# Moving the one-off blocks of a group to other chunks in the orders of four engines (adaptive-norm transformer layer, float32)

## The chip, the cores and the metric

One Trainium2 chip, one core of it. The metric is the device time of one execution in microseconds (us). The kernel before was run three times: 781.99, 783.02 and 783.76 us, median 783.02. The engines are TensorE (PE for its matmuls, PEld for its weight loads), VectorE (DVE), ScalarE (ACT), GpSimd (POOL) and SyncE (SP, which only issues DMAs). Each runs its own list of instructions in order; they meet at semaphores.

## The reference, cut to what matters

```
# x: 8 x 1024 x 256; D = 256, 16 heads of 16, feed-forward width 1024
mod = silu(c) @ wmod                     # sa, ca, ga, sb, cb, gb for each batch
h = layernorm(x) * (1 + ca) + sa
q, k, v = elu(h Wq + bq) + 1, elu(h Wk + bk) + 1, h Wv + bv
kv = k^T v            (per head);   k_sum = sum of k over the rows
out = (q kv) / (q . k_sum + 1e-6)
x = x + ga * (out Wo + bo)
h = layernorm(x) * (1 + cb) + sb
hid = h W1 + b1
act = relu(hid + g_f * sin(theta + 0.1 * hid))      # g_f: a factor for each feature
x = x + gb * (act W2 + b2)
```

## The kernel before, in words

The 8192 rows are cut into 16 groups of 512 rows, two to a batch. Linear attention needs the whole batch's k-v sums before any row of it can go on, so the kernel works on three groups at once. After a prologue of some 110 us that brings groups 0 to 3 through the projections, there are 16 *windows*, one for each group G. Window G does

- the feed-forward part of group G in eight *chunks* f = 0 to 7 of 128 features (`ffn_up`, `ffn_down`),
- the attention output and the second normalisation of group J = G+1 (`transpose_q`, `attention_out` in two halves, `add_x`, `stats_b`, `rstd_b`, `apply_b`, `transpose_h`, `h2_high`, `h2_low`),
- the first normalisation and the q, k, v projections of group H = G+4 (`stats_a`, `rstd_a`, `apply_a`, `transpose_a`, `hT_high`, `hT_low`, four times `project`, `negative_part`, `positive_part`, `exps`, `add_exp_k`, `add_exp_q`, `copy_v`, `sum_kv`), the last three of these for the group before it, H-1,
- q times the k sums and its normaliser for group J+1 (`q_times_ksum`, `normaliser`, `q_scale`).

Once in a batch, in the window of its first half (g = 0), the k-v sums of the next batch are read, transposed and multiplied by Wo (`read_kv`, `turn_kv`, `copy_prep`, `m_products`; `gate_m` follows in the window of g = 1). The windows of groups 0 to 11 have all of this. Those of 12 to 15 have no group H left (`do_a` is false), and there `late` = 1 puts the blocks of J one chunk later; window 12 still has the end of the projections (`do_kv`), window 15 has the feed-forward part alone.

A chunk c of the feed-forward part goes through the engines like this: PE `ffn_up` (6 matmuls of 512 columns into bank U[f%2]), ACT `turns`, DVE `fraction`, ACT `sine`, DVE `add_sine`, POOL `add_bias`, ACT `act_high`, DVE `act_low`, PE `ffn_down` (12 matmuls of 256 columns). It is staggered: in chunk c PE does `ffn_up(c)` and `ffn_down(c-3)`, DVE `add_sine(c-1)`, `fraction(c)` and `act_low(c-2)`, ACT `turns(c)`, `act_high(c-2)` and `sine(c)`, POOL `add_bias(c-1)`. `ffn_up(c)` waits for `add_sine(c-2)`, which frees its bank; `ffn_down` waits for `act_low`. In chunk 3 `ffn_down` begins a new group: it first fills both Y banks with the bias rows (L1166), and for that waits for `gate_out` (L886) to have read the old ones.

The order is written out by hand. In each engine's `window` function a loop over f calls the three or four steps above and, between them, the one-off blocks under `if f == ...`. The place of a call in the text and its f give the place in that engine's list; there is no planner and no due time. Every block starts with its waits. Those that matter here:

- `project(H, 0)` and `project(H, 1)` write the banks Q[0] and Q[1]; before that these hold the attention output (first half, Q[0]), the transposes of `transpose_q`, `transpose_a` and `transpose_h`; bank V holds the second half of the attention output and the values. `take(bank)` waits until the last user is read out.
- `negative_part(H, 0)` (L495) overwrites `er`, so it waits for `add_exp_q(H-1)`, first pair (L388), and for `add_exp_k`.
- `positive_part` (L782, L784) waits for `negative_part` of the same rows and frees the Q bank.
- `apply_a` (L765) waits for `rstd_a` on POOL (L361, L363), that for `stats_a` (L752, L757). `apply_b` (L848) waits for `rstd_b` (L370, L372), that for both `stats_b` (L835, L840).
- `turn_kv` (L1083) waits for `read_kv` (L792, L796, L800), `copy_prep` (L520) for `turn_kv`, and in a window of g = 0 `q_times_ksum` (L220) for `copy_prep`.
- `normaliser` (L815 to L822) waits for all of `q_times_ksum`, `q_scale` (L226) for `normaliser`, `transpose_q` (L1108) of the next window for `q_scale`.

Of the kernel before, what the change touches and what calls it, by code (L numbers as in the profile page):

```python
# [37 lines left out]
def adaln_block(nc, x, Wq, bq, Wk, bk, Wv, bv, Wo, bo, W1, b1, theta, w_re, w_im, W2, b2, c, wmod, out):  # L38
# [24 lines left out]
    with ctx:  # L63
# [267 lines left out]
        def _(gp):  # L331
# [98 lines left out]
            def window(b, g, do_a, do_b, do_kv):  # L430
# [32 lines left out]
        def _(act):  # L463
# [132 lines left out]
            def window(b, g, do_a, do_b, do_kv):  # L596
# [4 lines left out]
                for f in range(FC):  # L601
                    c = C + f

                    if f == 0 and do_kv:
                        negative_part(H - 1, 3)
                    if f == 7 and do_a:
                        negative_part(H, 2)
                    turns(c, f)
                    if f == 1 and do_kv:
                        exps(H - 1, 0)  # L610
                    if not (first and f < 2):
                        act_high(c - 2, (f - 2) % FC, first and f < 4)
                    if f == 0 and do_kv:
                        copy_v(H - 1, 1)
                    if f == 6 and do_a:
                        negative_part(H, 1)
                    if f == 6 and do_a:
                        copy_v(H, 0)
# [4 lines left out]
                    if f == 3 and do_a:  # L623
                        hT_high(H, 0, g)
                        hT_high(H, 1, g)
                    if f == late and do_b:
                        copy_qT(J, 0)
                        copy_qT(J, 1)
                    if f == 4 + late and do_b:
                        h2_high(J, 0, 1 - g)  # L630
                        h2_high(J, 1, 1 - g)
                    sine(c, f)
                    if f == 5 and g == 0 and not is_last(b):
                        copy_prep(b + 1, J)
# [7 lines left out]
        def _(dve):  # L642
# [306 lines left out]
            def window(b, g, do_a, do_b, do_kv):  # L949
# [7 lines left out]
                for f in range(FC):  # L957
# [3 lines left out]
                    if f == 2 + late and do_b:  # L961
                        add_x(J, 0, bj, gj)
                    if f == 4 and do_a:
                        hT_low(H, 0, g)
                        hT_low(H, 1, g)
                    if f == 4 + late and do_b:
                        apply_b(J, bj, gj)
                    if f == 0 and g == 1 and not is_last(b):
# [3 lines left out]
                    fraction(c, f)  # L972
                    if not (first and f < 2):
                        act_low(c - 2, (f - 2) % FC)
                    if f == 2 and not first:
                        gate_out(G - 1, before[0])
                    if f == 0 and do_a:
                        stats_a(H, bh, g)
                    if f == 3 + late and do_b:
                        stats_b(J, 1, bj, gj)  # L980
                    if f == 1 and do_a:
                        apply_a(H, bh, g)
                    if f == 6 and do_a:
                        positive_part(H, 1, bh, g)
                    if f == 2 + late and do_b:
                        add_x(J, 1, bj, gj)
                    if f == 2 + late and do_b:
                        stats_b(J, 0, bj, gj)
                    if f == 5 and do_a:
                        positive_part(H, 0, bh, g)  # L990
                    if f == 7 and do_b and do_next(b, g):
                        normaliser(J + 1)
                    if f == 4 and g == 0 and not is_last(b):
                        read_kv(b + 1)
                    if f == 4 + late and do_b:
                        h2_low(J, 0, 1 - g)
                        h2_low(J, 1, 1 - g)
                    if f == 7 and do_a:
                        positive_part(H, 2, bh, g)

# [8 lines left out]
        def _(pe):  # L1009
# [235 lines left out]
            def window(b, g, do_a, do_b, do_kv):  # L1245
# [6 lines left out]
                for f in range(FC):  # L1252
                    c = C + f
                    ffn_up(c, G, g, f)
                    if f == 4 and do_kv:
                        sum_kv(H - 1, 1)
                    if f == 2 + late and do_b:
                        attention_out(J, 1, bj)
                    if f == 6 and do_a:
# [9 lines left out]
                    if f == 5 and g == 0 and not is_last(b):  # L1269
                        turn_kv(b + 1)  # L1270
                    if f == 6 and do_a:
                        project(H, 2, bh)
                    if f == 3 and do_a:
                        transpose_a(H)
                    if f == 2 and do_kv:
                        sum_kv(H - 1, 0)
                    if f == 5 and do_a:
                        project(H, 0, bh)
# [35 lines left out]
```

## Time and profile before

| | |
|---|---|
| median of three runs | 783.02 us |
| the profiled execution: its own time, its span | 784.22 us, 782.4 us |
| PE busy | 717.6 us (92%) |
| DVE, ACT, POOL busy | 599.8, 432.8, 352.8 us |
| first window begins near | 110 us |
| a pair of full windows (g = 1 and g = 0) | 89.3 us |
| mean granted clock of TensorE | 0.974 |

The span runs from the first to the last instruction. A matmul's end in the trace is modelled: in a gapless stream each one starts about 0.16 us before the one ahead of it is shown to end, so gaps of PE are read from starts.

### The profile page before, as it was taken

How to read it: one execution, taken by the hardware profiler on the slowest of the kernel's cores; microseconds unless marked ns; L12 is line 12 of the kernel's file. 1: busy time of each engine (PE TensorE's matmuls, PEld its weight loads, DVE VectorE, ACT ScalarE, POOL GpSimd, SP SyncE). 2: the span in 40 equal slices, each digit the busy share in tenths (PEclk: the TensorE clock that was granted, in tenths of full speed). 3: DMA queues.
4: the chain of work that ended last, by engine and by line, in shares of the span. 5: the costliest groups of instructions: out<-in, count | busy, mean ns of one | idle time of the engine just before them, and what ended most of it. 6: DMA issues, size and time to landing. Idle time of an engine off the chain costs nothing.

```text
span 782.4 us, 11842 instructions
## 1 busy us (share of the span) xinstructions
PE 717.6 (92%) x4267; PEld 625.1 (80%) x4267; DVE 599.8 (77%) x1184; ACT 432.8 (55%) x682; POOL 352.8 (45%) x454
## 2 busy tenths in 40 slices
PE   6898888999999999999999999999989999889895
PEld 4577767888879787888888888888879788788785
DVE  4764688786887969786896968787796966978774
ACT  1333446565657566475756556475756656546463
POOL 3043424454553636345453635456444554635332
PEclk9979889999999999999999999999999999999999
DMA  5350000000020002000020001100000000000000
GB/s 191 110 185 0 15 1 1 13 29 1 8 81 15 28 1 88 1 27 15 1 89 14 28 1 44 46 15 28 0 35 15 28 1 35 1 28 1 34 28 28
DMA packets 9933, 25.60 MB, mean 33 GB/s; under 512 B 1026, under 2 KB 6222, under 8 KB 8852
## 3 DMA queue, kind: packets, MB, share of 16 engines
q1 hardware_dynamic: 9740, 24.81, 8.8%
q8 instruction: 34, 0.56, 0.3%
q14 instruction: 23, 0.19, 0.1%
q10 hardware_dynamic: 136, 0.05, 0.0%
HBM read 16.38 MB, written 8.48 MB: 32 GB/s over the span
## 4 chain that ended last, share of the span: by engine, by line
PE 52%; DVE 28%; issue 8%; ACT 5%; POOL 4%; DMA 1%; SPq 0%; POOLq 0%; ACTq 0%; DVEq 0%
PE U L1012 5%; PE U L1014 5%; PE U L1013 5%; DVE xn_a L765 4%; PE Y L1012 4%; DVE xn_b L848 4%; PE Y L1013 4%; PE Y L1014 4%; PE Q L1012 4%; DVE a_lo L875 3%; PE Q L1013 3%; PE Q L1014 3%; DVE wk L862 3%; DVE st_b L835 2%; ACT L501 2%
## 5 line engine op out<-in xcount | busy, mean ns | idle before, releaser
L1012 PE MATMUL Y<-w_hi,a_hi 128*128 128x256 f32 x512 | 149.5, 292 | 2.4 <-DVE a_lo L875 2.4
L1013 PE MATMUL Y<-w_lo,a_hi 128*128 128x256 f32 x512 | 144.6, 282 | 0.0
L1014 PE MATMUL Y<-w_hi,a_lo 128*128 128x256 f32 x512 | 144.6, 282 | 0.0
L405 POOL TENSOR_SCALAR wk<-wk,cst 128x512 f32<-128x512 f32 x128 | 89.5, 700 | 121.5 <-DVE wk L869 121.5
L862 DVE SCALAR_TENSOR_TENSOR wk<-U,nt 128x512 f32<-128x512 f32 x128 | 87.9, 686 | 72.7 <-ACT nt L546 72.0
L546 ACT ACTIVATE nt<-U,cst 128x512 int32<-128x512 f32 x128 | 87.9, 686 | 86.0 <-PE U L1014 84.3
L875 DVE SCALAR_TENSOR_TENSOR a_lo<-wk,a_hi 128x512 fp32r<-128x512 f32 x128 | 110.3, 862 | 29.2 <-ACT a_hi L560 29.2
L1012 PE MATMUL U<-h_hi,w_hi 128*128 128x512 f32 x256 | 110.2, 431 | 4.2 <-DVE wk L869 2.3
L552 ACT ACTIVATE wk<-wk,cst 128x512 f32<-128x512 f32 x128 | 92.3, 721 | 31.5 <-DVE wk L862 31.4
L869 DVE SCALAR_TENSOR_TENSOR wk<-wk,gcoef,U 128x512 f32<-128x512 f32 x128 | 93.9, 733 | 16.6 <-ACT wk L552 16.4
L1012 PEld LDWEIGHTS Y<-w_hi,a_hi 128*128 128x128 f32 x512 | 97.0, 189 | 7.5 <-DVE a_lo L875 3.4
L1014 PE MATMUL U<-h_hi,w_lo 128*128 128x512 f32 x256 | 102.4, 400 | 0.0
L1013 PE MATMUL U<-h_lo,w_hi 128*128 128x512 f32 x256 | 102.2, 399 | 0.0
L1013 PEld LDWEIGHTS Y<-w_lo,a_hi 128*128 128x128 f32 x512 | 96.7, 189 | 3.9
L495 ACT ACTIVATE er<-Q 128x512 f32<-128x512 f32 x64 | 37.9, 597 | 111.4 <-PE Q L1052 85.7
L1014 PEld LDWEIGHTS Y<-w_hi,a_lo 128*128 128x128 f32 x512 | 96.8, 189 | 0.0
L560 ACT ACTIVATE a_hi<-wk 128x512 fp32r<-128x512 f32 x128 | 79.7, 622 | 21.5 <-POOL wk L405 21.5
L380 POOL TENSOR_TENSOR kf<-kf,er 128x512 f32<-128x512 f32 x32 | 44.7, 1400 | 76.6 <-ACT er L501 76.1
L226 POOL TENSOR_TENSOR qp<-q_ring,rno 128x256 f32<-128x256 f32 x60 | 36.5, 639 | 83.4 <-DVE rno L822 83.4
L413 POOL TENSOR_TENSOR xr<-zv,xr 128x256 f32<-128x256 f32 x64 | 45.9, 750 | 32.5 <-DVE zv L886 32.5
L1012 PEld LDWEIGHTS U<-h_hi,w_hi 128*128 128x128 f32 x256 | 49.3, 192 | 13.3 <-DVE wk L869 5.1
L1014 PEld LDWEIGHTS U<-h_hi,w_lo 128*128 128x128 f32 x256 | 49.0, 192 | 11.3
(184 smaller groups left out, 1534.2 us busy)
## 6 DMA issues: line engine op xcount, KB each, us to landing
xr<-in_L_attn_x SPq DMA_DIRECT2D x8, 1024.0 KB, 5.7
out<-xr SPq DMA_DIRECT2D x16, 512.0 KB, 2.6
stage<-in_L_ffn_W SPq DMA_DIRECT2D x2, 1024.0 KB, 6.3
q_ring<-in_L_wmod SPq DMA_DIRECT2D x1, 1536.0 KB, 6.4
ga_b<-full_rows SPq DMA_DIRECT2D x8, 128.0 KB, 2.7
bv_b<-full_rows SPq DMA_DIRECT2D x8, 128.0 KB, 3.0
gb_b<-full_rows SPq DMA_DIRECT2D x8, 128.0 KB, 2.9
stage<-in_L_attn_Wq SPq DMA_DIRECT2D x1, 256.0 KB, 9.1
```

The lines of the kernel that those rows point to most:

```text
L380: gp.tensor_tensor(kf[:, t, :], kf[:, t, :], er[:, t, D:QK], ALU.add).then_inc(k_s, 1)
L405: gp.tensor_scalar(wk[:, f % 4, :], wk[:, f % 4, :], 1.0, cst[:, c // FC // GPB, FC + f:FC + f + 1], ALU.mult, ALU.add).then_inc(tb_s, 1)
L413: gp.tensor_tensor(place, zv[:, t, :], place, ALU.add).then_inc(y_out, 1)
L546: act.activation(turns_i[:, f % 2, :], U[f % 2][:, :], ACT.Identity, scale=0.1 / TURN, bias=cst[:, c // FC // GPB, f:f + 1]).then_inc(y_s, 1)
L552: act.activation(wk[:, f % 4, :], wk[:, f % 4, :], ACT.Sin, scale=SIN_SCALE, bias=cst[:, c // FC // GPB, 2 * FC + f:2 * FC + f + 1]).then_ ...
L560: act.activation(a_hi[:, f % 2, :], wk[:, f % 4, :], ACT.Relu).then_inc(ahi_s, 1)
L862: dve.scalar_tensor_tensor(out=wk[:, f % 4, :], in0=U[f % 2][:, :], scalar=0.1 / TURN, in1=turns_i[:, f % 2, :], op0=ALU.mult, op1=ALU.sub ...
L869: dve.scalar_tensor_tensor(out=wk[:, f % 4, :], in0=wk[:, f % 4, :], scalar=gcoef[:, f:f + 1], in1=U[f % 2][:, :], op0=ALU.mult, op1=ALU.a ...
L875: dve.scalar_tensor_tensor(out=a_lo[:, f % 2, :], in0=wk[:, f % 4, :], scalar=0.0, in1=a_hi[:, f % 2, :].bitcast(F32), op0=ALU.max, op1=AL ...
L1012: pe.matmul(out, a[0], b[0], start=first, stop=False)
L1013: pe.matmul(out, a[0], b[1], start=False, stop=False)
L1014: return pe.matmul(out, a[1], b[0], start=False, stop=last)
```

## The change

Nothing is computed differently and no instruction is added or removed. One-off blocks move to another chunk, or to another place within a chunk, in the lists of PE, DVE, ACT and POOL. SP's list stays. For a full window (`late` = 0), with the blocks in the order of the new text:

| f | PE after | DVE after | ACT after | POOL after |
|---|---|---|---|---|
| 0 | up, down, transpose_q | positive_part(H-1,3), gate_m, add_sine, fraction, act_low, stats_a | negative_part(H-1,3), copy_v(H-1,1), turns, act_high, copy_qT 0, 1, sine | add_bias |
| 1 | up, down, attention_out 0, 1 | apply_a, add_sine, fraction, act_low, add_x 0, stats_b 0 | exps 0, turns, act_high, exps 1, sine | rstd_a, add_bias |
| 2 | up, down, transpose_a | add_sine, fraction, gate_out, act_low, add_x 1 | turns, act_high, sine | add_exp_k, add_bias |
| 3 | up, down (bias rows), sum_kv 0, 1 | hT_low 0, stats_b 1, add_sine, fraction, act_low | hT_high 0, 1, turns, act_high, sine | residual, rstd_b, add_bias |
| 4 | up, down, transpose_h | hT_low 1, apply_b, add_sine, fraction, read_kv, act_low | turns, act_high, h2_high 0, sine | add_bias |
| 5 | up, turn_kv, down, project 0, 1 | h2_low 0, 1, add_sine, fraction, act_low | h2_high 1, turns, copy_prep, act_high, negative_part 0, 1, sine | add_bias |
| 6 | up, down, m_products, project 2 | positive_part 0, add_sine, fraction, act_low, positive_part 1, normaliser | copy_v 0, turns, act_high, sine | q_times_ksum, add_exp_q, add_bias |
| 7 | up, down, project 3 | add_sine, fraction, act_low, positive_part 2 | negative_part 2, turns, act_high, sine | add_bias, q_scale |

Before, these stood elsewhere: PE `attention_out 1` ahead of `ffn_down` in f = 2, `sum_kv 0` in f = 2 and `sum_kv 1` in f = 4 ahead of `ffn_down`, `transpose_a` in f = 3, `turn_kv` behind `ffn_down` in f = 5, `project 1` ahead of `ffn_down` in f = 6, `m_products` in f = 7. DVE `apply_a` at the end of f = 1, `add_x 0` at the head and `add_x 1`, `stats_b 0` at the end of f = 2, `stats_b 1` at the end of f = 3, both `hT_low` in f = 4, `read_kv` and both `h2_low` at the end of f = 4, `normaliser` in f = 7, `gate_out` behind `act_low`. ACT both `hT_high` behind `act_high` in f = 3, both `h2_high` in f = 4, `copy_prep` at the end of f = 5, `negative_part 1` in f = 6. POOL `rstd_a` at the end of f = 0, `add_exp_k` in f = 1, `add_exp_q` behind `add_bias` in f = 4, `q_times_ksum` behind `add_bias` in f = 5. The core of the diff (POOL, PE, and what moves on DVE and ACT):

```diff
@@ gpsimd window
+                    if f == 6 and do_b and do_next(b, g):
+                        q_times_ksum(J + 1, b + 1, g)
-                    if f == 1 and do_kv:
+                    if f == 2 and do_kv:
                         add_exp_k(H - 1)
+                    if f == 1 and do_a:
+                        rstd_a(H)
+                    if f == 6 and do_kv:
+                        add_exp_q(H - 1, b + LEAD - 1 if g == 0 else b + LEAD, 1 - g)
...
-                    if f == 0 and do_a:
-                        rstd_a(H)
-                    if f == 5 and do_b and do_next(b, g):
-                        q_times_ksum(J + 1, b + 1, g)
-                    if f == 4 and do_kv:
-                        add_exp_q(H - 1, b + LEAD - 1 if g == 0 else b + LEAD, 1 - g)
@@ scalar window
+                    if f == 5 + late and do_b:
+                        h2_high(J, 1, 1 - g)
...
+                    if f == 4 + late and do_b:
+                        h2_high(J, 0, 1 - g)
...
+                    if f == 5 and do_a:
+                        negative_part(H, 1)
@@ vector window
+                    if f == 1 and do_a:
+                        apply_a(H, bh, g)
...
+                    if f == 3 + late and do_b:
+                        stats_b(J, 1, bj, gj)
...
+                    if f == 4 and g == 0 and not is_last(b):
+                        read_kv(b + 1)
                     if not (first and f < 2):
                         act_low(c - 2, (f - 2) % FC)
...
+                    if f == 1 + late and do_b:
+                        add_x(J, 0, bj, gj)
+                    if f == 1 + late and do_b:
+                        stats_b(J, 0, bj, gj)
@@ tensor window
                     ffn_up(c, G, g, f)
-                    if f == 4 and do_kv:
-                        sum_kv(H - 1, 1)
-                    if f == 2 + late and do_b:
-                        attention_out(J, 1, bj)
-                    if f == 6 and do_a:
-                        project(H, 1, bh)
-                    if f == 7 and g == 0 and not is_last(b):
-                        m_products(b + 1)
+                    if f == 5 and g == 0 and not is_last(b):
+                        turn_kv(b + 1)
                     if not (first and f < 3):
                         ffn_down(c - 3, G - (f < 3), (f - 3) % FC)
+                    if f == 5 and do_a:
+                        project(H, 0, bh)
+                    if f == 5 and do_a:
+                        project(H, 1, bh)
...
+                    if f == 3 and do_kv:
+                        sum_kv(H - 1, 0)
...
+                    if f == 2 and do_a:
                         transpose_a(H)
...
+                    if f == 1 + late and do_b:
+                        attention_out(J, 1, bj)
+                    if f == 3 and do_kv:
+                        sum_kv(H - 1, 1)
```

## Rows read from the trace of the kernel before

**Rows 1.** The page: busy time of each engine, and the chain by engine.
```profile
PE 717.6 (92%) x4267; PEld 625.1 (80%) x4267; DVE 599.8 (77%) x1184; ACT 432.8 (55%) x682; POOL 352.8 (45%) x454
...
PE 52%; DVE 28%; issue 8%; ACT 5%; POOL 4%; DMA 1%; SPq 0%; POOLq 0%; ACTq 0%; DVEq 0%
```

**Rows 2.** Waits of PE, whole span: who waits for whom, us, times, longest.
```profile
PE Q L1139 <- DVE xn_b L848: 15.5, 15, 2.3
PE Y L1166 <- DVE zv L886: 11.1, 12, 1.0
PE KV L1083 <- DVE kvm L800: 6.5, 6, 1.1
...
PE Y L1012 <- DVE a_lo L875: 2.4, 3, 1.5
```

**Rows 3.** Busy time of stretches: length, each engine (instructions), clock, DMA, GB/s.
```profile
334.35:377.59 43.24, 41.49 (x260) 36.79 (x258) 34.49 (x67) 26.65 (x43) 22.02 (x28) 1.00 0.05 17
377.59:423.67 46.08, 43.30 (x269) 38.33 (x268) 38.30 (x76) 27.14 (x44) 22.11 (x28) 1.00 0.12 41
...
704.00:709.00 5.00, 5.00 (x23) 4.52 (x24) 4.14 (x7) 2.85 (x5) 4.30 (x6) 0.66 0.00 0
```

**Rows 4.** Timeline of PE in window g = 1: start, length, line, [idle before, releaser].
```profile
337.50 1.89 PE L1127 MATMUL Q<-mg,qT 128*128 128x256 f32 x8
...
347.65 0.70 PE L1166 MATMUL Y<-b_rows,ones_r 128*128 128x512 f32 x2 [0.96 <-DVE zv L886]
...
355.14 1.09 PE L1139 MATMUL Q<-ident,xn_b 128*128 128x128 f32 x8 [0.79 <-DVE xn_b L848]
...
355.99 0.48 PE L1012 MATMUL U<-h_hi,w_hi 128*128 128x512 f32 x1
...
357.48 0.28 PE L1012 MATMUL Y<-w_hi,a_hi 128*128 128x256 f32 x1
...
358.90 0.39 PE L1012 MATMUL Q<-wqkv_hi,hT_hi 128*128 128x512 f32 x1
...
361.23 0.39 PE L1012 MATMUL U<-h_hi,w_hi 128*128 128x512 f32 x1
```

**Rows 5.** Timeline of DVE, the same window.
```profile
334.26 1.40 DVE L752 BATCH_NORM_STATS2 st_a<-xr 128x6 f32<-128x256 f32 x4
...
339.73 1.37 DVE L875 SCALAR_TENSOR_TENSOR a_lo<-wk,a_hi 128x512 fp32r<-128x512 f32 x1 [2.29 <-ACT a_hi L560]
341.02 2.70 DVE L765 TENSOR_SCALAR xn_a<-xr,mv_a,rs_a 128x256 f32<-128x256 f32 x4
...
344.24 0.73 DVE L869 SCALAR_TENSOR_TENSOR wk<-wk,gcoef,U 128x512 f32<-128x512 f32 x1
344.90 0.68 DVE L862 SCALAR_TENSOR_TENSOR wk<-U,nt 128x512 f32<-128x512 f32 x1
...
346.23 1.27 DVE L886 TENSOR_TENSOR zv<-Y,gb_b 128x512 f32<-128x512 f32 x2
...
364.14 0.68 DVE L875 SCALAR_TENSOR_TENSOR a_lo<-wk,a_hi 128x512 fp32r<-128x512 f32 x1
```

**Rows 6.** Timeline of POOL, the same window.
```profile
336.44 1.02 POOL L363 TENSOR_TENSOR rs_a<-ve_a,expo 128x4 f32<-128x4 f32 x1
...
347.59 2.82 POOL L413 TENSOR_TENSOR xr<-zv,xr 128x256 f32<-128x256 f32 x4 [1.82 <-DVE zv L886]
...
356.50 2.98 POOL L388 TENSOR_TENSOR q_ring<-q_ring,er 128x512 f32<-128x512 f32 x2
...
360.12 3.29 POOL L220 TENSOR_TENSOR qp<-q_ring,kvT_ks 128x256 f32<-128x256 f32 x4
```

**Rows 7.** Timeline of ACT, the same window; last its waits for `add_exp_q`.
```profile
355.84 1.27 ACT L536 ACTIVATE h_hi<-Q,cst 128x512 fp32r<-128x512 f32 x2 [1.19 <-PE Q L1139]
356.99 0.72 ACT L552 ACTIVATE wk<-wk,cst 128x512 f32<-128x512 f32 x1
...
ACT er L495 <- POOL q_ring L388: 4.4, 2, 2.9
```

More of the change, by code:

```diff
@@ L602, in window @@
                     c = C + f
+                    if f == 5 + late and do_b:
+                        h2_high(J, 1, 1 - g)
                     if f == 0 and do_kv:
                         negative_part(H - 1, 3)
+                    if f == 6 and do_a:
+                        copy_v(H, 0)
+                    if f == 0 and do_kv:
+                        copy_v(H - 1, 1)
+                    if f == 3 and do_a:
+                        hT_high(H, 0, g)
+                    if f == 3 and do_a:
+                        hT_high(H, 1, g)
+                    if f == 1 and do_kv:
+                        exps(H - 1, 0)
                     if f == 7 and do_a:
@@ L608, in window @@
                     turns(c, f)
-                    if f == 1 and do_kv:
-                        exps(H - 1, 0)
+                    if f == 5 and g == 0 and not is_last(b):
+                        copy_prep(b + 1, J)
                     if not (first and f < 2):
                         act_high(c - 2, (f - 2) % FC, first and f < 4)
-                    if f == 0 and do_kv:
-                        copy_v(H - 1, 1)
-                    if f == 6 and do_a:
-                        negative_part(H, 1)
-                    if f == 6 and do_a:
-                        copy_v(H, 0)
+                    if f == 4 + late and do_b:
+                        h2_high(J, 0, 1 - g)
+                    if f == late and do_b:
+                        copy_qT(J, 0)
                     if f == 1 and do_kv:
@@ L972, in window @@
                     fraction(c, f)
+                    if f == 2 and not first:
+                        gate_out(G - 1, before[0])
+                    if f == 4 and g == 0 and not is_last(b):
+                        read_kv(b + 1)
                     if not (first and f < 2):
                         act_low(c - 2, (f - 2) % FC)
-                    if f == 2 and not first:
-                        gate_out(G - 1, before[0])
+                    if f == 2 + late and do_b:
+                        add_x(J, 1, bj, gj)
+                    if f == 6 and do_a:
+                        positive_part(H, 1, bh, g)
                     if f == 0 and do_a:
                         stats_a(H, bh, g)
[L979 to L997, printed above, removed]
                     if f == 7 and do_a:
                         positive_part(H, 2, bh, g)
+                    if f == 6 and do_b and do_next(b, g):
+                        normaliser(J + 1)
+                    if f == 1 + late and do_b:
+                        add_x(J, 0, bj, gj)
+                    if f == 1 + late and do_b:
+                        stats_b(J, 0, bj, gj)
             windows(window)
@@ L1268, in window @@
                         attention_out(J, 0, bj)
-                    if f == 5 and g == 0 and not is_last(b):
-                        turn_kv(b + 1)
+                    if f == 6 and g == 0 and not is_last(b):
+                        m_products(b + 1)
+                    if f == 3 and do_kv:
+                        sum_kv(H - 1, 0)
                     if f == 6 and do_a:
                         project(H, 2, bh)
-                    if f == 3 and do_a:
+                    if f == 2 and do_a:
                         transpose_a(H)
[L1275 to L1278, printed above, removed]
+                    if f == 1 + late and do_b:
+                        attention_out(J, 1, bj)
+                    if f == 3 and do_kv:
+                        sum_kv(H - 1, 1)
                     if f == 4 + late and do_b:
```

22 lines of the change are left out of this document (9 added, 13 removed).

## The prediction

> **What bounds the kernel now.** I read the page's busy times and chain first [rows 1]: PE is busy 92% of the span and holds 52% of the chain, DVE 28%. So PE is nearly the bound, and the most that an order can give back is PE's standing still. The second view is PE's waits [rows 2]. Behind the prologue three of them recur in nearly every window: `transpose_h` for `apply_b` (15.5 us, 15 times), the bias rows of `ffn_down` for `gate_out` (11.1 us, 12 times), `turn_kv` for `read_kv` (6.5 us, 6 times). A matmul that need not wait starts 0.16 us before the one ahead is shown to end, so each stall costs 0.16 us more than its row: 17.9, 13.0 and 7.5 us. The third view is the table of stretches [rows 3]: a window of g = 1 takes 43.24 us, one of g = 0 46.08, at full clock; near the end, in the windows without projections, the clock falls to 0.66 over 5 us, twice, and each time right behind a long stall of `transpose_h` (up to 2.3 us, rows 2).
>
> The timelines tell why PE stands still [rows 4 to 6]. The stalls lie in chunks 2 to 5, where PE has little beside the feed-forward part and DVE works without a break; in chunks 5 to 7 PE has the four projections and DVE and ACT wait for it. DVE is also slower there than it need be: `apply_a` took 2.70 us and an `act_low` 1.37 while POOL ran `add_exp_k`; an `act_low` with POOL quiet took 0.68 [rows 5].
>
> **The change, part by part.** No instruction is added, so the sum is over waits. I follow one full window through its new order with durations of rows 4 to 7. PE's steps from start to start [rows 4]: `transpose_h` 0.85 (taken for every transpose), `ffn_up` 1.49 behind a transpose and 1.38 otherwise, `ffn_down` 1.42, `project` 2.33.
>
> *Chunk 4, `transpose_h`.* `stats_b` 0 and 1 are now done in chunks 1 and 3 and `rstd_b` (1.02 us for its power, as `rstd_a` in rows 6) is over before `apply_b` begins at the head of chunk 4. `apply_b` no longer waits and has no POOL work beside it, because the next `add_bias` waits for the `add_sine` behind it: 1.4 us instead of 1.76. On PE two `sum_kv` and an `ffn_down` more lie ahead of `transpose_h`; I get xn_b some 0.3 us before PE asks for it in a full window, and 0.5 us before in a late one, where `stats_b 1` moves from the end of chunk 4 to its head. All 15 stalls go: **-17.9 us**. If `rstd_b` were late after all, half of it stays: -9.
>
> *Chunk 3, the bias rows.* `gate_out` cannot start before `ffn_down` of chunk 2 ends. From the start of `ffn_up(2)` that is 1.49 + 1.42 + 0.16 = 3.1 us, then `gate_out` 1.27 and `act_low` 0.68, or up to 1.37 because `residual` (2.82 us on POOL) starts beside it: 5.1 to 5.8 us with hops. PE gets there after up, down, `transpose_a` and up, 1.49 + 1.42 + 0.85 + 1.49 = 5.25 us. So a stall of 0 to 0.5 us stays even when DVE is on time. DVE late is the other bound: if `add_sine(0)` is what lets `ffn_up(2)` go, DVE has act_low 1.37, `add_x` 0.68 (as a fraction), `stats_b` 1.0 (half of `stats_a` and its ends), two more steps 1.41, `gate_out` 1.27 and act_low 1.37 to do, 7.1 us, and with the fraction between them 7.8; less 0.08 us of overlap at each of 8 steps it is 7.1, a stall of 1.8. In my walk `fraction(0)` ends 3.0 us into the window (`ffn_up(0)` 1.4, `turns` 0.72, `fraction` 0.68, hops), `act_low` at 3.6, `stats_a` at 5.4 (1.40 and its four short ends), POOL's `rstd_a` at 6.8; `apply_a` waits for that at the head of chunk 1 and takes 1.4, `add_sine(0)` ends at 8.9. PE comes to `ffn_up(2)` after 1.38 + 1.42 + 0.85 + 1.49 + 1.42 and two halves of `attention_out` of some 1.8 us each [rows 4], at 10.2: 1.2 us to spare. I take the value nearer to that, 0.4 us, for 11 windows, against 1.11 now: **-7.8 us**, with ends of -12.2 (no stall) and +7.6 (1.8 each).
>
> The Trainium skill has a rule on this in "SBUF — State Buffer", section "Who interferes with whom": a VectorE instruction with two SBUF inputs and a GpSimd one that reads SBUF take turns at a shared port, and whichever was issued first keeps it for the whole instruction. The rows agree as far as they go (0.68 against 1.37 us, rows 5). By that rule `act_low`, queued behind `gate_out`, might get there before `residual` and keep its 0.68 us; the stall would then be nil and the sum 4 us lower. I keep the 0.4.
>
> *Chunk 5, `turn_kv`.* `read_kv` moves ahead of `act_low`, and `add_exp_q`, beside which its parts ran, leaves for chunk 6. `turn_kv` is asked for earlier too, before `ffn_down`. I get 0.2 us of stall for 1.25: **-6.3 us** for six, with ends of 0 and -7.5.
>
> *Chunks 5 and 6, the new wait.* `add_exp_q` now follows `q_times_ksum` on POOL, and ACT's `negative_part(H, 0)` waits for its first pair. From the start of `transpose_h`: `h2_high` ready at 1.4, `sine(4)` 2.0, second `h2_high` 2.6, `h2_low` 3.4, `add_sine(4)` 4.0, `add_bias(4)` 4.8, `q_times_ksum` 3.29 us to 8.1, half of `add_exp_q` 1.49 to 9.5, `negative_part` 0.6 to 10.1, `positive_part` 0.8 to 10.9 [rows 6, 7]. PE needs the bank for `project(H, 2)` after 0.85 + 1.49 + 1.42 + 2 x 2.33 + 1.38 + 1.42 = 11.2 us. So ACT stands still for 4 to 6 us in every window, and behind `negative_part` on its queue stand `negative_part 1`, `sine(5)`, `copy_v 0` and chunk 6, but PE has the two projections to do meanwhile. Cost **0**, by a margin of 0.35 us in windows of g = 1 and about 1.8 in those of g = 0 (`turn_kv` and `m_products` lie between there). With the cover gone each us is paid in 6 or 12 windows. Before, this wait was 4.4 us in the whole run [rows 7].
>
> *Chunks 6 and 7.* `normaliser` comes a chunk sooner, `q_scale` ends 1 to 2 us before `transpose_q` needs it, `add_sine(6)` about 1.8 us before the next `ffn_up(0)`: 0.
>
> *Late windows.* Window 12 loses the 1.5 us that an `ffn_down` waited for `act_low` behind the exponentials [rows 2]: **-1.4**, since `exps 0` now runs ahead of `turns(1)`. The fallen clock costs 0.34 x 5 = 1.7 us, twice [rows 3]; with the stalls ahead of it gone I let it go: **-3.4** (0 if it falls anyway). `h2_low 1` now stands before `add_sine(5)` in chunk 6 there: +0.4 each, **+1.2**.
>
> *Both halves of `attention_out` together* spare one change from float32 matmuls to the other kind; the first matmul behind such a change took 0.48 us against 0.39 [rows 4]. At 0.09 to twice that in 15 windows: **-1** (0 to -2.9). For small stalls of 0.1 to 0.2 us that such a walk overlooks I add **+1** (0 to +6).
>
> Sum: -17.9 - 7.8 - 6.3 - 1.4 - 3.4 + 1.2 - 1 + 1 = -35.6 us. Against the profiled execution's 784.2 us (1.8 us outside its span) this is 748.6; that execution lies 1.2 us above the median of the runs shown, so the predicted median is **747.4 us**.
>
> **The rivals.** *DVE stays late in chunks 1 to 3.* The wait of `apply_a` for POOL's power, now ahead of `add_sine(0)` on DVE, holds up `ffn_up(2)` and all that follows, and the bias rows stall 1.8 us in each of 11 windows: 0.7 x 11 = 7.6 lost where I count 7.8 won, 15.4 us more: 763 us. For it: DVE has no pause from chunk 0 to chunk 4 in my walk. Against it: `apply_a` and `read_kv` get rid of POOL beside them.
>
> *PE never waits in a full window.* The stall of 0.4 us and that of `turn_kv` vanish and the pairing gives its 2.9 us: 747.4 - 4.4 - 1.2 - 1.9 = 740 us. For it: the margins elsewhere are a few tenths, on either side.
>
> *The two POOL blocks become the bound* (slower). `q_times_ksum` and half of `add_exp_q` take 4.8 us on the way to `project(H, 2)`. Were they to take twice that, as `act_low` did beside POOL [rows 5], PE would stand still 4.4 us in six windows and 3.0 in the other six: 747.4 + 44 = 792 us, slower than before. It decides at 4.8 + 0.35 us; the whole gain is eaten from about 4.1 us more than the rows say. Against it: DVE has little to do while POOL is at it (its next work waits for ACT).
>
> *Nothing gained.* The stalls may only change place, because DVE's work between chunks 1 and 4 is the same in sum; time 782 to 784. Against it: in chunks 5 to 7 PE sets the pace before, DVE and ACT wait there, and the blocks move towards that.
>
> **How the numbers follow.** Chances: my forecast (742 to 757 us) 0.60, DVE late (757 to 775) 0.22, PE never waiting 0.08, nothing gained 0.04, POOL the bound 0.06. The likeliest is 747.4. The range takes in the forecast, most of the third case and the lower half of the second: 739 to 767. A measurement here tells 0.2% (1.6 us) from no change. Faster by more than that: 0.60 + 0.22 + 0.08 = 0.90; within it 0.04; slower 0.06.
>
> **What would show it.** Right: the row of `transpose_h` waiting for xn_b is gone from PE's waits, that of the bias rows is under 5 us, that of `turn_kv` near 1; stretches of about 41.5 and 42.9 us for the two windows; four xn_a in 1.4 us; a new ACT wait for `add_exp_q` of 50 us or more that nobody on PE follows; no stretch of low clock near the end. Wrong: PE waiting at Q[0] for `positive_part` in chunk 6 (POOL the bound), or at `ffn_up(2)`, `ffn_up(3)` and the bias rows for DVE.

## The result and the profile after

The changed kernel takes 733.0 us (median of four runs, 731.4 to 736.4) against 782.5 us: a ratio of 0.938, 95% interval 0.934 to 0.942. The forecast was 747.4 us with a range of 739 to 767: right in sign, 14 us too little in size. The profiled execution took 731.41 us with a span of 729.6. Lines of VectorE's part stand 2 lower in the text of the new kernel, those of TensorE's part 4.

The page after (busy time of each engine, and the chain by engine) answers to [rows 1]:

```profile
PE 697.8 (96%) x4267; PEld 617.3 (85%) x4267; DVE 558.3 (77%) x1184; ACT 430.1 (59%) x682; POOL 362.7 (50%) x454
...
PE 84%; DVE 7%; issue 3%; ACT 2%; POOL 1%; DMA 1%; SPq 0%; POOLq 0%; ACTq 0%; DVEq 0%
```

The instruction counts are the same. PE holds 84% of the chain where it held 52%. DVE's work became shorter by 41.5 us without losing an instruction: by instruction, `apply_a` (by 14.3 us), `act_low` (14.2), `read_kv` (9.2) and `apply_b` (6.8) became shorter, which before ran in part beside POOL's products (`apply_a` below: 1.38 us where it was 2.70).

Of the three rows of [rows 2] that recurred, the one of `transpose_h` has no counterpart behind the prologue; of the other two one small stall each is left, in the last windows. Two rows are new: 1.5 us at `transpose_q` of the first window, and at `ffn_up` 0.55 us in the first window and 0.9 and 0.7 us at the heads of windows 13 and 14 (PE's waits, us, times, longest):

```profile
PE U L1016 <- DVE wk L871: 2.2, 3, 0.9
...
PE Q L1112 <- DVE kf L786: 1.5, 1, 1.5
...
PE Y L1170 <- DVE a_lo L877: 0.6, 1, 0.6
PE KV L1087 <- DVE kvm L802: 0.2, 1, 0.2
```

The table of stretches for a window of g = 1, one of g = 0 and the late windows 12 to 14 answers to [rows 3] (length, then busy time of PE, PEld, DVE, ACT, POOL, clock, DMA share, GB/s):

```profile
309.26:349.96 40.70, 40.70 (x258) 36.76 (x257) 32.61 (x68) 26.38 (x43) 21.69 (x27) 1.00 0.06 20
349.96:392.20 42.24, 42.24 (x269) 38.14 (x267) 33.08 (x73) 27.05 (x44) 23.52 (x30) 1.00 0.11 42
...
598.81:633.07 34.26, 32.96 (x208) 28.91 (x207) 26.89 (x52) 22.74 (x36) 19.51 (x25) 1.00 0.05 20
633.07:663.19 30.12, 29.27 (x180) 26.18 (x181) 25.80 (x47) 17.53 (x28) 17.14 (x23) 1.00 0.05 19
663.19:692.44 29.25, 29.10 (x181) 26.18 (x181) 24.15 (x43) 17.53 (x28) 14.05 (x19) 1.00 0.06 23
```

In the eleven full windows behind the first PE's busy time is the whole stretch: no row shows it standing still. They were forecast at 41.5 and 42.9 us, and were 43.2 and 46.1.

Timelines of the second of these windows around the bias rows, of DVE, POOL and PE (start, length, line, operation, [idle before, releaser]), answer to [rows 4 to 6]:

```profile
356.71 1.38 DVE L767 TENSOR_SCALAR xn_a<-xr,mv_a,rs_a 128x256 f32<-128x256 f32 x4 [1.42 <-POOL rs_a L363]
358.01 0.74 DVE L871 SCALAR_TENSOR_TENSOR wk<-wk,gcoef,U 128x512 f32<-128x512 f32 x1
...
360.00 0.68 DVE L830 TENSOR_TENSOR xr<-Q,xr 128x512 f32<-128x512 f32 x1
...
363.42 1.29 DVE L888 TENSOR_TENSOR zv<-Y,gb_b 128x512 f32<-128x512 f32 x2
364.63 0.68 DVE L877 SCALAR_TENSOR_TENSOR a_lo<-wk,a_hi 128x512 fp32r<-128x512 f32 x1
```
```profile
359.50 2.97 POOL L380 TENSOR_TENSOR kf<-kf,er 128x512 f32<-128x512 f32 x2
...
364.79 3.19 POOL L413 TENSOR_TENSOR xr<-zv,xr 128x256 f32<-128x256 f32 x4 [1.47 <-DVE zv L888]
```
```profile
365.26 0.40 PE L1018 MATMUL U<-h_hi,w_lo 128*128 128x512 f32 x1
365.50 0.62 PE L1170 MATMUL Y<-b_rows,ones_r 128*128 128x512 f32 x2
365.96 0.28 PE L1016 MATMUL Y<-w_hi,a_hi 128*128 128x256 f32 x1
```

`act_low` begins 0.16 us before `residual` and takes 0.68 us; `residual` takes 3.19 us instead of 2.82. The bias rows follow the matmul ahead of them after 0.24 us, which is PE's own pace.

ScalarE's new wait for `add_exp_q` is there as foretold, 5.7 us in each of twelve windows where [rows 7] have two such waits, and no row of PE follows it. The row names no releaser, but each of the twelve ends 0.08 us after the first product of `add_exp_q`:

```profile
ACT er L495 <- issue: 67.9, 12, 5.7
```

### The profile page after: what moved, and what is told of

Read it like the earlier page. It is cut to its first block, busy times and chain, and to the rows that moved or that the text cites. A ratio compares the mean times of both kernels' runs of the same rounds, so it can differ in the third digit from the quotient of the medians.

```text
span 729.6 us, 11842 instructions
## 1 busy us (share of the span) xinstructions
PE 697.8 (96%) x4267; PEld 617.3 (85%) x4267; DVE 558.3 (77%) x1184; ACT 430.1 (59%) x682; POOL 362.7 (50%) x454
## 4 chain that ended last, share of the span: by engine, by line
PE 84%; DVE 7%; issue 3%; ACT 2%; POOL 1%; DMA 1%; SPq 0%; POOLq 0%; ACTq 0%; DVEq 0%
PE Y L1016 8%; PE Y L1018 8%; PE Y L1017 8%; PE U L1016 8%; PE U L1018 7%; PE U L1017 7%; PE Q L1016 4%; PE Q L1017 4%; PE Q L1018 4%; PE KV L1077 3%; PE V L1131 3%; PE Q L1131 3%; PE V L1016 2%; PE V L1018 2%; PE V L1017 2%
## 5 line engine op out<-in xcount | busy, mean ns | idle before, releaser
L405 POOL TENSOR_SCALAR wk<-wk,cst 128x512 f32<-128x512 f32 x128 | 91.6, 716 | 212.6 <-DVE wk L871 210.7
L1016 PE MATMUL Y<-w_hi,a_hi 128*128 128x256 f32 x512 | 145.5, 284 | 1.1 <-DVE a_lo L877 0.9
L871 DVE SCALAR_TENSOR_TENSOR wk<-wk,gcoef,U 128x512 f32<-128x512 f32 x128 | 93.2, 728 | 12.7 <-ACT wk L552 12.3
L1017 PE MATMUL U<-h_lo,w_hi 128*128 128x512 f32 x256 | 100.7, 394 | 0.0
L877 DVE SCALAR_TENSOR_TENSOR a_lo<-wk,a_hi 128x512 fp32r<-128x512 f32 x128 | 96.0, 750 | 1.3 <-ACT a_hi L560 1.3
L784 DVE TENSOR_SCALAR q_ring<-Q 128x256 f32<-128x256 f32 x64 | 26.8, 419 | 74.2 <-ACT er L495 70.2
L380 POOL TENSOR_TENSOR kf<-kf,er 128x512 f32<-128x512 f32 x32 | 47.5, 1503 | 49.1 <-ACT er L501 48.5
L413 POOL TENSOR_TENSOR xr<-zv,xr 128x256 f32<-128x256 f32 x64 | 51.1, 829 | 26.5 <-DVE zv L888 26.5
```

Of the source, the lines that this page charges most:

```text
L380: gp.tensor_tensor(kf[:, t, :], kf[:, t, :], er[:, t, D:QK], ALU.add).then_inc(k_s, 1)
L405: gp.tensor_scalar(wk[:, f % 4, :], wk[:, f % 4, :], 1.0, cst[:, c // FC // GPB, FC + f:FC + f + 1], ALU.mult, ALU.add).then_inc(tb_s, 1)
L413: gp.tensor_tensor(place, zv[:, t, :], place, ALU.add).then_inc(y_out, 1)
L871: dve.scalar_tensor_tensor(out=wk[:, f % 4, :], in0=wk[:, f % 4, :], scalar=gcoef[:, f:f + 1], in1=U[f % 2][:, :], op0=ALU.mult, op1=ALU.a ...
L877: dve.scalar_tensor_tensor(out=a_lo[:, f % 2, :], in0=wk[:, f % 4, :], scalar=0.0, in1=a_hi[:, f % 2, :].bitcast(F32), op0=ALU.max, op1=AL ...
L1016: pe.matmul(out, a[0], b[0], start=first, stop=False)
```

## The experiments

Times are medians of four runs, of the last attempt five; the kernel before took 780.7 to 781.0 us beside them.

**PE's order alone.**

```
  # gpsimd, scalar, vector window: as before
  # tensor window: as in the change
```

> TensorE's new order alone, the other engines in the order of before. Theory (the gain needs both sides: PE's new order only gives the others a later deadline for apply_b and gate_out, and asks for turn_kv earlier): the stall at the bias rows stays 1 to 1.5 us, that of transpose_h about 1 us, that of turn_kv grows to some 2.5 us, as read_kv is as late as before; 780 to 795 us in all, windows of 43 to 44 (g = 1) and 46 to 48 us (g = 0). Rival 1 (PE's order alone carries it): 733 to 745 us. Rival 2 (the other engines alone carry it): 782 us, windows as before.

Measured: 797.5 us, ratio 1.024 (1.019 to 1.028). PE's waits:

```profile
PE KV L1083 <- DVE kvm L800: 16.5, 7, 2.5
PE Q L1139 <- DVE xn_b L848: 14.6, 15, 2.1
PE Y L1166 <- DVE zv L886: 8.5, 12, 0.7
```

All three stalls stay, and `turn_kv`, asked for earlier, waits twice as long. PE's order by itself removes nothing. The time lies 2.5 us above the forecast's range: the windows of g = 0 took 49 us, not 46 to 48, and in five of the six the granted clock fell behind the `turn_kv` stall (a mean of 0.66 over 222 to 227 us).

**The other three orders alone, PE's as before.**

```
  # gpsimd, scalar, vector window: as in the change
  # tensor window: as before
```

> The new order of VectorE, ScalarE and GpSimd, TensorE in the order of before. Theory: about half the gain. No stall at the bias rows (sum_kv and ffn_up lie between ffn_down(2) and them) and none at turn_kv, but ScalarE's hT_high now stands ahead of turns(3) and waits for a transpose_a that PE still does late, so ffn_down(1) and transpose_h stall by 1.2 and 0.6 us: 755 to 768 us, windows of 42.5 and 44 us. Rival 1 (PE's order carries it): 775 to 790 us. Rival 2 (the other engines carry it, since apply_a, read_kv and act_low are rid of GpSimd beside them): 733 to 742 us.

Measured: 788.3 us, ratio 1.012 (1.008 to 1.015): a miss. The three stalls are gone, but one new row costs 37.9 us. PE's waits, then ACT, then DVE around it in a window of g = 1:

```profile
PE U L1016 <- DVE wk L871: 37.9, 26, 2.7
```
```profile
349.77 1.26 ACT L486 ACTIVATE hT_hi<-Q,cst 128x512 fp32r<-128x512 f32 x2 [4.63 <-PE Q L1036]
350.93 0.69 ACT L546 ACTIVATE nt<-U,cst 128x512 int32<-128x512 f32 x1
```
```profile
350.49 0.75 DVE L773 SCALAR_TENSOR_TENSOR hT_lo<-Q,cst,hT_hi 128x512 fp32r<-128x512 f32 x1 [2.84 <-ACT hT_hi L486]
```

`hT_high` stands ahead of `turns(3)` now, but PE's old order brings `transpose_a` only behind `ffn_down` of chunk 3. ACT waits 4.6 us, DVE's `hT_low` behind it 2.8, and `add_sine(2)` behind that frees the bank of `ffn_up(4)` too late. The granted clock fell behind that stall in some windows. The time lies in the range of rival 1, but not for its reason, as the next run shows.

**The same with `hT_high` and `hT_low` in their old places.**

```
@@ scalar window
-                    if f == 3 and do_a:          # ahead of turns
-                        hT_high(H, 0, g)
-                        hT_high(H, 1, g)
...
+                    if f == 3 and do_a:          # behind act_high
+                        hT_high(H, 0, g)
+                        hT_high(H, 1, g)
@@ vector window: hT_low(H, 0, g) from f == 3 to f == 4
```

> The run with PE's old order and the new orders of the other three engines, but hT_high and hT_low back in their old places on ScalarE and VectorE (hT_high behind act_high of chunk 3, both hT_low at the head of chunk 4). That run took 788.3 us, with one stall of 2.86 us at ffn_up(4) in 11 full windows and a lower clock behind it in those of g = 1. Theory (it is hT_high, asked for before turns(3) while PE's old order brings transpose_a after ffn_down(3), that blocks ScalarE and through it add_sine(2)): the stall goes, and what the new orders of the others gain without PE's shows: 755 to 772 us, no PE row at U L1016 above 10 us in all, stretches near 43 to 44 us. Rival (the orders of the others do not fit PE's old order in other places as well): 778 us or more, the stall moved to another step.

Measured: 744.8 us, ratio 0.956 (0.951 to 0.960). The stretches of a window of g = 1 and one of g = 0:

```profile
316.37:357.55 41.18, 40.97 (x259) 36.65 (x258) 32.58 (x68) 26.22 (x43) 21.98 (x27) 1.00 0.06 20
357.55:400.90 43.35, 42.73 (x268) 37.98 (x267) 33.33 (x73) 26.79 (x44) 23.87 (x31) 1.00 0.11 41
```

The theory holds in kind and the gain is larger than its 755 to 772 us: about three quarters of what the change brings comes from DVE, ACT and POOL, with PE's list untouched. The move of the `hT` blocks alone cost 43 us there. PE's order, with the `hT` blocks moved, brings the last 12 us, and it is what lets `hT_high` stand where it stands.

**`add_exp_q` back in chunk 4.**

```
@@ gpsimd window, behind add_bias
-                    if f == 6 and do_kv:
+                    if f == 4 and do_kv:
                         add_exp_q(H - 1, ...)
```

> The changed kernel with add_exp_q alone back behind add_bias in chunk 4. ScalarE's wait of some 5.7 us before negative_part 0 goes in every window. Theory (PE sets the pace, that wait is covered): windows of g = 1 stay at 40.7 us; in those of g = 0 read_kv has GpSimd beside it again (its ksr parts 1.05 us instead of 0.29) and turn_kv stalls by about 1.2 us: 42.2 becomes 43.5, in all +7 us, near 740. Rival (the wait costs something all the same): windows of g = 1 get shorter than 40.7 by 0.5 us or more, and the total is below 735.

Measured: 747.0 us, ratio 0.957 (0.954 to 0.961); 40.70 us for g = 1 and 43.94 for g = 0:

```profile
319.46:360.16 40.70, 40.70 (x258) 36.77 (x257) 32.58 (x68) 26.72 (x43) 23.04 (x28) 1.00 0.07 20
360.16:404.10 43.94, 42.48 (x268) 38.05 (x267) 35.17 (x73) 27.26 (x44) 22.72 (x29) 1.00 0.12 40
```

Windows of g = 1 don't change: the long ACT wait costs nothing. In those of g = 0 `read_kv` runs beside POOL again and `turn_kv` costs 1.7 us, more than the kernel before paid (1.24 from start to start); it is asked for earlier, too. The forecast was half of this, +7 us.

**The margin of that wait: two and six more POOL products ahead of `add_exp_q`.**

```
@@ gpsimd window
                     if f == 6 and do_a:
+                        for i in range(PAD):          # 2 or 6
+                            gp.tensor_tensor(free tile, q_ring[...], kvT_ks[...], ALU.mult)
                         add_exp_q(...)
```

> The changed kernel with two more products of 128x256 on GpSimd, into a free tile, ahead of add_exp_q in chunk 6 of windows 0 to 11. It measures the margin of ScalarE's new wait for add_exp_q, which the prediction put at 0.35 us in windows of g = 1 and about 1.8 in those of g = 0; the profile of the changed kernel has 0.45 and 1.2 us between the end of positive_part 0 and the matmul that needs its bank. One such product took about 0.8 us (L220: 841 ns), two delay the wait by some 1.6. Theory (a thin margin, then each us is paid): 1.6 - 0.45 = 1.15 us in six windows, 1.6 - 1.2 = 0.4 in the other six, some 9 us: about 742 us, windows of 41.9 and 42.6 us instead of 40.7 and 42.2, and a PE wait at Q[0] for positive_part (L784) in the rows. Rival 1 (the cover is deeper than it looks, since what stands behind the bank can slip): 733 to 735 us. Rival 2 (a late ScalarE makes everything behind it late too, more than one for one): 755 us and more.

> The same with six products, some 4.9 us. Theory: (4.9 - 0.45) x 6 + (4.9 - 1.2) x 6 = 49 us, about 782 us: all that the change gained. Together with the two-product run the slope gives the price: 3.3 us x 12 = 39 us between the two. Rival 1 (deeper cover): under 765 us. Rival 2 (backlog multiplies): over 795 us. This is the mechanism of the rival 'the two POOL blocks become the bound', which put the whole gain at about 4.1 us more than the rows say.

Measured: 741.2 us, ratio 0.950 (0.947 to 0.954), and 789.9 us, ratio 1.012 (1.009 to 1.014). One product took 0.73 us. Stretches of two products for g = 1 and g = 0:

```profile
313.50:355.26 41.76, 41.00 (x259) 36.83 (x258) 32.53 (x69) 26.24 (x43) 23.99 (x32) 1.00 0.06 20
355.26:397.66 42.40, 42.40 (x269) 38.06 (x267) 33.01 (x74) 26.84 (x44) 23.96 (x32) 1.00 0.11 42
```

The two products put `negative_part` off by 1.39 us, as each overlaps the one ahead a little, and cost 1.07 and 0.14 us: margins of 0.3 us (forecast 0.35) and 1.25 us (forecast 1.8). Six put it off by 4.1 us and cost 2.9 us in a window of g = 0 as the margin says (45.13 us), but 6.4 in one of g = 1. There the stall itself is 3.65 us (3.49 by its row), and the granted clock fell behind it; the stretches of six products, one across the stall in each kind of window, g = 0 first:

```profile
327.00:335.00 8.00, 7.07 (x40) 6.21 (x41) 7.16 (x14) 5.80 (x11) 2.49 (x4) 1.00 0.00 1
...
370.00:376.00 6.00, 3.58 (x10) 2.90 (x10) 3.73 (x8) 4.19 (x8) 2.82 (x3) 0.61 0.00 0
```

A mean of 0.61 lies near the lower of the two levels (1.2 GHz, 0.50). The theory of a single price falls short there: one for one in windows of g = 0, but 6.4 us for the 3.8 beyond the margin in those of g = 1, and 789.9 us lies between the theory's 782 and its second rival's 795. Some 4 us more on POOL's path undo the whole change, as the rival "POOL the bound" had it; that its 4.1 us fits so well is in part luck, since it was to eat a smaller gain (35.6 us) and had no fall of the clock in it.

**`act_low` behind `add_x` in chunk 2, so that `residual` starts first.**

```
@@ vector window, f == 2, behind gate_out
+                    add_x(J, 1, bj, gj)
                     act_low(c - 2, (f - 2) % FC)
-                    add_x(J, 1, bj, gj)
```

> The changed kernel with act_low behind add_x 1 in chunk 2, so that GpSimd's residual starts before it. Theory (whichever of the two starts first keeps the port for its whole instruction): this act_low takes 1.2 to 1.4 us instead of 0.68, ends 1.2 us later, and the bias rows stall about 1.1 us in 11 windows: +12 us, near 745. Rival (they share, or start order does not matter, and act_low was fast for another reason): act_low stays below 0.8 us, it ends 0.6 us later, the stall is 0.4 us: +4.5 us, near 737.

Measured: 742.4 us, ratio 0.951 (0.948 to 0.955); every full window behind the first 0.7 to 0.8 us longer, between the two forecasts (745 and 737). DVE, POOL and PE, as in the fences above:

```profile
370.82 1.29 DVE L888 TENSOR_TENSOR zv<-Y,gb_b 128x512 f32<-128x512 f32 x2
372.03 0.68 DVE L830 TENSOR_TENSOR xr<-V,xr 128x512 f32<-128x512 f32 x1
372.63 0.86 DVE L877 SCALAR_TENSOR_TENSOR a_lo<-wk,a_hi 128x512 fp32r<-128x512 f32 x1
```
```profile
372.20 3.27 POOL L413 TENSOR_TENSOR xr<-zv,xr 128x256 f32<-128x256 f32 x4 [1.47 <-DVE zv L888]
```
```profile
372.67 0.40 PE L1018 MATMUL U<-h_hi,w_lo 128*128 128x512 f32 x1
373.54 0.74 PE L1170 MATMUL Y<-b_rows,ones_r 128*128 128x512 f32 x2 [0.47 <-DVE a_lo L877]
374.12 0.28 PE L1016 MATMUL Y<-w_hi,a_hi 128*128 128x256 f32 x1
```

`act_low` starts 0.43 us after `residual` and takes 0.86 us, 0.18 more than in the other order: far from the 1.37 of [rows 5] that I had as its worst, which stood beside `add_exp_k`. In both cases it ends 0.55 us after the end of the one product that was ahead of it, in all 12 windows of the kernel before and all 11 here; the product of `add_exp_k` takes 1.30 us, one of the four of `residual` 0.74. PE stalls 0.63 us, most of it the 0.6 us of `add_x` ahead of `act_low`, and the bias rows behind the stall take 0.58 us from start to start instead of 0.46.

**The second `stats_b` at the end of its chunk.**

```
@@ vector window, f == 3 + late
-                    stats_b(J, 1, bj, gj)        # ahead of add_sine
...
+                    stats_b(J, 1, bj, gj)        # behind act_low
```

> The changed kernel with stats_b of the second half alone put from the head of its chunk (3, or 4 in late windows) to its end, behind add_sine, fraction and act_low. Theory (transpose_h no longer waits because the statistics come early enough for POOL's power and apply_b): rstd_b starts about 2.0 us later (add_sine 0.72, fraction 0.68, act_low 0.68 less overlaps), apply_b at the head of chunk 4 must wait for it, and of the 2.0 us some 0.7 are slack; transpose_h stalls 0.8 to 1.3 us in 15 windows, +10 to +18 us: 743 to 751 us, a row of PE Q L1143 waiting for DVE xn_b, windows of g = 1 at 41.5 to 42.0 us. Rival (the statistics were not what held transpose_h up, it is the place of transpose_h in PE's list, with two sum_kv and an ffn_down more ahead of it): 733 to 736 us, no such row.

Measured: 754.8 us, ratio 0.967 (0.964 to 0.970). The row of `transpose_h` is back:

```profile
PE Q L1143 <- DVE xn_b L850: 13.3, 15, 2.4
```

0.8 us in a window of g = 1 and 1.2 in one of g = 0, as the theory says, but 2.2 to 3.3 us in each of the three late ones, which it had priced like the others (the 3.3 with a fall of the granted clock behind the stall); the time lies 4 us above the forecast's range. So this stall is a matter of when the statistics are done, and the late place of `transpose_h` in PE's list alone doesn't cover them.

**`apply_a`, `rstd_a` and `add_exp_k` in their old places.**

```
@@ gpsimd window
-                    if f == 2 and do_kv: add_exp_k(H - 1)
-                    if f == 1 and do_a: rstd_a(H)
+                    if f == 1 and do_kv: add_exp_k(H - 1)
...
+                    if f == 0 and do_a: rstd_a(H)      # last
@@ vector window, f == 1
-                    apply_a(H, bh, g)                  # first
...
+                    apply_a(H, bh, g)                  # behind act_low
```

> The changed kernel with three blocks alone in their places of before: rstd_a at the end of GpSimd's chunk 0, add_exp_k in its chunk 1, apply_a behind act_low in VectorE's chunk 1. Theory 1 (parting apply_a from add_exp_k is a part of the gain: together they took 2.70 us instead of 1.38, and VectorE has no pause from chunk 1 to chunk 3): VectorE is 1.3 us later at the statistics and at gate_out, the bias rows stall again by about 1 us in 11 windows, 743 to 748 us, with a PE row at Y L1170. Theory 2 (no gain lies there: the wait of apply_a for the power, 1.42 us of VectorE's idle time in the new order, goes when the block stands three steps later, and this pays for the slower apply_a): 732 to 737 us, windows of 40.7 and 42.2 us as before. I hold theory 2 for the likelier.

Measured: 751.2 us, ratio 0.963 (0.960 to 0.966). I held the wrong theory for the likelier, and the right one priced the loss too low (743 to 748 us). DVE in a window of g = 1:

```profile
326.12 0.69 DVE L864 SCALAR_TENSOR_TENSOR wk<-U,nt 128x512 f32<-128x512 f32 x1 [2.25 <-ACT nt L546]
326.72 0.69 DVE L877 SCALAR_TENSOR_TENSOR a_lo<-wk,a_hi 128x512 fp32r<-128x512 f32 x1
327.34 2.84 DVE L767 TENSOR_SCALAR xn_a<-xr,mv_a,rs_a 128x256 f32<-128x256 f32 x4
330.10 0.68 DVE L830 TENSOR_TENSOR xr<-Q,xr 128x512 f32<-128x512 f32 x1
```

`add_x` begins 12.21 us into the window (it opens at 317.89) instead of 10.06 in the like window of the changed kernel: 1.45 us from an `apply_a` that runs beside `add_exp_k` (2.84 against 1.39), and 0.82 from idle time. I had counted that idle time as gone with the wait for the power. It isn't: `fraction(1)` waits for ACT's `turns(1)`, which in the new order of ACT stands behind `exps 0` (before, `turns(1)` came first), and an `apply_a` at the head of the chunk fills that hole. The bias rows stall 0.9 us again, `ffn_up(2)` 0.5.

**An attempt to do better: the late windows.**

```
@@ vector window, late only
   normaliser: the sum in f == 6 as now, its two short ends in f == 7 behind fraction
   h2_low(J, 1, 1 - g): in f == 6 from ahead of add_sine to behind it
```

> An attempt at a better version: the changed kernel, in the late windows (12 to 15) alone with the normaliser cut in two, its sum in chunk 6 as now and its two short ends behind fraction of chunk 7, and with h2_low of the second half behind add_sine in chunk 6. The profile of the changed kernel has stalls of 1.07 and 0.86 us at ffn_up(0) of windows 13 and 14, for which add_sine(6) stands behind the 2 us of the normaliser, and three of 0.3 us at ffn_up(6). Theory: the first two fall to about 0.2 and the three go, 2.4 us less: about 730.6 us, a ratio to the kernel before lower by 0.003, which five rounds can hardly tell by the time alone, so the stretches of the profile decide: 29.4 us for window 13, 28.4 for 14. Rival: act_low, behind the short ends, is late for ffn_down of the next chunk 0, and the stalls only change place: 733 us, stretches unchanged.

Measured: 731.7 us (729.8 to 733.3), ratio 0.938 (0.935 to 0.940): no difference that can be told. The stretches of windows 12 to 14:

```profile
602.06:634.90 32.84, 32.55 (x209) 29.04 (x208) 25.59 (x50) 22.10 (x35) 18.85 (x24) 1.00 0.06 21
634.90:664.90 30.00, 29.29 (x182) 25.81 (x181) 25.86 (x47) 17.95 (x29) 17.87 (x24) 1.00 0.05 19
664.90:694.29 29.39, 29.15 (x180) 25.97 (x181) 24.46 (x45) 17.53 (x28) 13.83 (x19) 1.00 0.06 23
```

Window 12 became 1.4 us shorter; in 13 and 14 the stalls only changed place, as the rival says. No run here beat the changed kernel by what can be told.

## Why the prediction was too low in gain

The two profiled spans differ by 52.8 us. The windows give 47.7 of it, where the forecast had 35.6. The other 5.1 us lie ahead of the first window, in code that the change doesn't touch, where TensorE's granted clock differed. The stretch of the kernel before, then of the changed one:

```profile
0.00:107.74 107.74, 88.08 (x423) 67.49 (x424) 64.68 (x167) 35.78 (x56) 32.79 (x44) 0.89 0.26 91
```
```profile
0.00:102.65 102.65, 84.01 (x424) 65.86 (x424) 65.10 (x167) 36.38 (x57) 32.77 (x44) 0.93 0.27 95
```

In the profiles of all these kernels this part ends between 102.65 and 107.74 us, on the whole the later the lower its mean clock (0.93 for 102.7, 0.88 for 107.2), and the run with `add_exp_q` back in chunk 4, with all the other new orders, stands at 107.23. So this is a spread from execution to execution, and the 784.22 us from which the sum started had drawn its upper end. Why the clock differs there stays open.

*The bias rows: the step that failed.* I kept a stall of 0.4 us in 11 windows, as if `act_low` might be slowed by `residual`; it began first and was not slowed, the stall is 0, and the term is -12.3 us from start to start instead of -7.8. It is the largest term that was mis-sized; two others, below, had been put at nothing. Beside the walk stood the rule of the Trainium skill, "SBUF — State Buffer", section "Who interferes with whom": what is issued first keeps the shared port, the other waits. I quoted it, worked out what it would give, and set it aside. The rows agree with it: first come, `act_low` keeps its 0.68 us and the first of `residual`'s four instructions pays (1.11 us, the others 0.74); second, `act_low` pays itself, 0.86, and then `residual`'s second instruction (1.18). The order of issue could have been read: in the kernel before `residual` starts 0.09 us behind the shown end of `gate_out` [rows 5, 6], while DVE's next instruction starts 0.08 us ahead of such an end.

*`turn_kv`*: I kept 0.2 us, it is 0 in full windows: some 1 us, as window 12 has a new stall of 0.3.

*The small stalls.* The trace of before shows 0.12 to 0.15 us at the `ffn_up` behind `sum_kv` in every full window, some 0.1 at `transpose_q` in those of g = 0, and one of 1.06 at 121.56 us in the first window. I left them out of the sum, and even added 1 us for new ones; about 3 us. The first window needs care: before, its first 6 us ran at the lower clock level (0.50), after at 1.00, and there the two new stalls came. In the run on the late windows, which has the same order here, its head ran at the lower level too and it has no stall, at 41.09 us; of the 3.65 us by which it became shorter, 0.4 are thus the clock's.

*What follows a stall.* In a full window of before the stalls add up to 2.3 us (g = 1) and 3.5 us (g = 0), yet the windows became 2.41 and 3.94 us shorter. Work right behind a stall runs slower: from start to start the bias rows took 0.54 us before and 0.46 after, `transpose_h` 0.85 and 0.79, the four matmuls of the k sums behind `turn_kv` 0.48 and 0.37. Together about 3 us that no row of waits holds.

*Late windows*: -9.9 us measured, -10.8 forecast. The clock stays at 1.00 there, as I let it; against that stand two new stalls of 1.07 and 0.86 us at `ffn_up(0)`, where `add_sine(6)` waits behind the `normaliser`; I had written 0. That the sum came so near is in part luck: stalls of 1.2 and 0.5 us at `ffn_up(1)` of windows 13 and 14, which I had not counted, are gone.

*Both halves of `attention_out` together*: -1 forecast, nothing found; up, down and both halves take as long as before. The two ones cancel out in the sum. All these terms add up to some 11 of the 12.1 us that the windows gave beyond the forecast; the rest is not placed.

What held: `transpose_h` (15 stalls gone, and back with the statistics put late), the price of 0 for ACT's wait with its margin in windows of g = 1 (in those of g = 0 it is 1.25 us, not 1.8), `apply_a` at 1.38 us, and DVE in time at `ffn_up(2)`: `add_sine(0)` ends 8.8 us into the window, 8.9 in the walk. The rival "PE never waiting" is what happened in the full windows; its price was 7 us too high, because it too was made from the three recurring rows alone. Its chance of 0.08 was too small: the two stalls that I kept were a few tenths each, on margins that my walk could not tell from zero. One reading was wrong: the two falls of the clock near the end came behind `transpose_h` stalls of 1.99 and 1.97 us, and none came behind the longest, 2.32 us in window 12.

## What to carry to other kernels

When a reordering takes every wait from the bounding engine, read the floor from that engine's busy work, window by window, not from a sum over the large rows of its waits: small stalls and the slow steps behind each stall go too, here some 6 us. The lists of in-order engines fit each other only as a set: one list alone made this kernel slower by 2.4%, the other three alone by 1.2%, all together faster by 6.2%, and two blocks put back turned the second into 4.4% faster. Before a block that waits is moved ahead of others, look which partner's list must bring its input earlier, and what hole it fills there.

## What the runs showed of the hardware

Of two instructions that compete, VectorE's and GpSimd's, the one that began clearly first kept its time: `act_low` 0.68 us begun 0.16 us ahead of `residual`, 0.86 us begun 0.43 behind. The second is done 0.55 us after the end of the one instruction ahead of it (`act_low`, above), so what it loses depends on how much of that one is left. A lead of 0.06 us by the trace was not enough: with `apply_a` back in its old place, its second instruction began 0.06 us ahead of a product of `add_exp_k` and took 1.49 us instead of 0.40, the product its 1.28. All four took 2.84 against 1.38 us.

The granted clock fell to its lower level behind a stall of TensorE of 3.49 us (by its row, as all of these) and stayed at 1.00 across one of 2.62, in the same kernel; but in that kernel's first window one of 2.68 was followed by a fall, a mean of 0.66 over 141 to 146 us. With PE's order alone it fell behind the 2.5 us of `turn_kv` in five windows of g = 0 and not in the first. In the run with three of the new orders, the same stall of 2.70 us at `ffn_up(4)` was followed by a lower clock in some windows of g = 1 and not in others, as two stretches of that run show:

```profile
149.11:193.26 44.15, 41.23 (x258) 36.68 (x257) 32.62 (x68) 26.26 (x43) 21.97 (x27) 1.00 0.06 19
331.22:376.95 45.73, 42.82 (x258) 38.08 (x257) 32.60 (x68) 26.25 (x43) 21.95 (x27) 0.96 0.05 18
```

PE's time without work is 2.9 us in both; the second is 1.6 us longer, all of it PE's busy time. So the length of the stall alone doesn't decide; what does stays open.
